# Feed-forward as seven block products in place of eight, with its hidden activations kept in DRAM

## The chip, the cores and the metric

One NeuronCore of a Trainium2 chip runs the whole program. The metric is the device time of one execution in microseconds; the median of three runs of the kernel before is 1933.07 us (1931.42 to 1933.79).

## The reference, cut to what matters

The input is x, two batches of 1024 rows (positions) by 32x32 = 1024 features, in fp32. Layer 0 normalises each row, runs a decaying scan over the rows, adds x, normalises again, and applies the feed-forward that the change rewrites. Layer 1 is made of four products with 512 channels, a small elementwise expression, a normalisation over the whole batch and a residual.

```python
fn = _ln(ssm_out, g_ffn, b_ffn).reshape(b, s, d * d)             # 1024 x 1024 per batch
h = jax.nn.gelu(fn @ W1 + bb1, approximate=False)                # 1024 x 4096
y = (h @ W2 + bb2).reshape(b, s, d, d)                           # 1024 x 1024
return ssm_out + y
# layer 1: t, p, g = Wt @ x, Wp @ x, Wg @ x (512 channels); z = Wz @ rbf(t, p, g); normalise; + x
```

## The kernel before

**Arithmetic.** TensorE (PE) multiplies fp32r values. To keep the precision of fp32, every operand is held as a high part (the value rounded by a copy to fp32r) and a low part (value minus high part), and each 128x128 by 128x512 product is three matmuls that accumulate in PSUM: high by high, high by low, low by high (`three`, lines 808 to 812). The high part of a weight slab is made by ScalarE (ACT, line 373), the low part by GpSimd (POOL, line 276), which reads the raw slab and the high part. The low part of a hidden tile is made by VectorE (DVE, line 555).

**Stages.** Per batch: row statistics, transposes, decay and scan (DVE, lines 568 to 633), second normalisation with transposes into `act_hi`/`act_lo` (lines 442 to 450, 662, 339, 907), the feed-forward, then the layer 1 stages G and P (`gp_tiles`), T (`t_tile`) and Z (line 999 on). In stages T and Z the first batch overlaps with the start of the second one. PSUM is two tensors of four 128x512 banks each, A and C.

**Feed-forward.** Eight rounds (`ff_round`) per batch, a hardware loop on every engine except for round 0. A round takes four 128-wide slabs of W1: eight tiles (four slabs by two column halves) of 8 x 3 = 24 matmuls into A; ACT turns each tile into GELU twice, once as fp32 (`part`, line 465) and once rounded (`hid_hi`, line 466); DVE makes `hid_lo`. Then eight row tiles by two halves by four slabs by three = 192 matmuls into C with the four slabs of W2, and DVE adds C into `acc` (line 695). The hidden activations never leave SBUF. A batch so has 3072 matmuls in its feed-forward, half for W1 and half for W2.

**What sets the order.** Each engine runs its own instruction stream in order, and waits on semaphores. SyncE (SP) issues all loads of slabs (512 KB each, line 177) into a ring of two `raw` buffers, each free when POOL has read it. DVE adds the bias `bb2` to `acc` in one burst of eight 128x1024 additions before the last round (line 711); both of their inputs lie in SBUF, while line 695 and line 748 read one input from PSUM.

## Time and profile before

| what | us |
|---|---|
| median of 3 runs | 1933.07 |
| span of the profiled execution, first to last instruction | 1928.7 |
| PE busy | 1837.0 |
| DVE busy | 569.6 |
| ACT busy | 484.7 |
| POOL busy | 475.4 |
| DMA moved, whole span | 111.39 MB |

The profiled execution gives the span alone, no time with what lies around it; the median stands 4.4 us above this span. Matmuls overlap in the pipeline, so that the spacing between their starts, not their duration, is what one of them costs. Some matmul records are missing, so counts of instructions are taken from the code.

### The profile page before, as it was taken

The page shows a single profiled execution, that of the slowest core. Times are in us where ns is not written, and L with a number is a line of the kernel's source. Part 1 is how long each engine was busy: PE and PEld are TensorE (multiplying, and loading weights), DVE is VectorE, ACT ScalarE, POOL GpSimd, SP SyncE. Part 2 cuts the span into 40 slices and gives each one's busy share as a digit, 9 for nine tenths or more (in the row PEclk, how much of TensorE's full clock was granted, in tenths as well). Part 3 has the DMA queues.
Part 4 walks back from the last instruction along what each step waited for, and adds up shares of the span by engine and source line. Part 5 has one row for each costly group of instructions (what it writes and reads, how often), then busy time and mean ns, then how long its engine had stood idle before and what let it go on. Part 6 is the DMA issues. An engine that isn't in the chain of part 4 may idle for free.

```text
span 1928.7 us, 20029 instructions
## 1 busy us (share of the span) xinstructions
PE 1837.0 (95%) x8268; PEld 1506.2 (78%) x8268; DVE 569.6 (30%) x666; ACT 484.7 (25%) x643; POOL 475.4 (25%) x265
## 2 busy tenths in 40 slices
PE   4699999999999999999977999999999999999995
PEld 2588888888888888888656888888888888888884
DVE  4932111111211152215488212121211112541144
ACT  4341211213131212112445120303122120321133
POOL 3541211202130221022227120213121120301122
PEclk9899999999999999999998999999999999999998
DMA  5020111102021111211124110102011120101112
GB/s 212 33 81 29 66 44 43 65 22 65 22 76 33 65 43 44 87 66 45 45 96 146 51 66 22 65 25 84 22 65 43 43 65 22 65 22 44 43 44 87
DMA packets 31236, 111.39 MB, mean 58 GB/s; under 512 B 4064, under 2 KB 4192, under 8 KB 31200
## 3 DMA queue, kind: packets, MB, share of 16 engines
q1 hardware_dynamic: 30672, 110.88, 16.8%
q8 instruction: 26, 0.43, 0.1%
q10 hardware_dynamic: 528, 0.00, 0.0%
q14 instruction: 10, 0.08, 0.0%
HBM read 102.48 MB, written 8.39 MB: 57 GB/s over the span
## 4 chain that ended last, share of the span: by engine, by line
PE 89%; DVE 7%; issue 1%; POOL 1%; ACT 1%; DMA 0%; SPq 0%; DVEq 0%; ACTq 0%; POOLq 0%
PE A L810 17%; PE A L812 17%; PE A L811 17%; PE C L812 12%; PE C L811 12%; PE C L810 12%; DVE hs L625 2%; DVE act_hi L662 1%; PE C L839 1%; PE C L849 1%; DVE st L568 1%; DVE acc L633 1%; DVE zsb L584 1%; POOL w_lo L276 1%; DVE xn L550 0%
## 5 line engine op out<-in xcount | busy, mean ns | idle before, releaser
L276 POOL TENSOR_TENSOR w_lo<-raw,w_hi 128x1024 fp32r<-128x1024 f32 x160 | 385.6, 2427 | 1361.6 <-ACT w_hi L373 1361.6
L810 PE MATMUL A<-act_hi,w_hi 128*128 128x512 f32 x1408 | 550.0, 391 | 5.6 <-DVE act_lo L555 4.6
L812 PE MATMUL A<-act_hi,w_lo 128*128 128x512 f32 x1408 | 548.3, 389 | 0.0
L811 PE MATMUL A<-act_lo,w_hi 128*128 128x512 f32 x1408 | 548.3, 389 | 0.0
L810 PE MATMUL C<-w_hi,hid_hi 128*128 128x512 f32 x1024 | 398.3, 389 | 0.0
L811 PE MATMUL C<-w_lo,hid_hi 128*128 128x512 f32 x1024 | 398.3, 389 | 0.0
L812 PE MATMUL C<-w_hi,hid_lo 128*128 128x512 f32 x1024 | 398.3, 389 | 0.0
L373 ACT ACTIVATE w_hi<-raw 128x1024 fp32r<-128x1024 f32 x160 | 162.5, 1057 | 656.9 <-PE C L812 564.5
L810 PEld LDWEIGHTS A<-act_hi,w_hi 128*128 128x128 f32 x1408 | 264.5, 188 | 60.9 <-issue 4.8
L695 DVE TENSOR_TENSOR acc<-C,acc 128x1024 f32<-128x1024 f32 x128 | 156.8, 1225 | 512.0 <-PE C L812 512.0
L812 PEld LDWEIGHTS A<-act_hi,w_lo 128*128 128x128 f32 x1408 | 264.6, 188 | 55.0
L811 PEld LDWEIGHTS A<-act_lo,w_hi 128*128 128x128 f32 x1408 | 264.7, 188 | 54.2
L555 DVE TENSOR_TENSOR hid_lo<-part,hid_hi 128x512 fp32r<-128x512 f32 x144 | 117.2, 818 | 555.5 <-ACT hid_hi L466 554.7
L811 PEld LDWEIGHTS C<-w_lo,hid_hi 128*128 128x128 f32 x1024 | 192.3, 188 | 39.9
L810 PEld LDWEIGHTS C<-w_hi,hid_hi 128*128 128x128 f32 x1024 | 192.3, 188 | 39.9
L812 PEld LDWEIGHTS C<-w_hi,hid_lo 128*128 128x128 f32 x1024 | 192.3, 188 | 39.8
L465 ACT ACTIVATE part<-A,b1g 128x512 f32<-128x512 f32 x128 | 88.2, 689 | 427.6 <-PE A L812 427.6
L466 ACT ACTIVATE hid_hi<-A,b1g 128x512 fp32r<-128x512 f32 x128 | 87.3, 682 | 0.0
L724 DVE CUSTOM_DVE_ANT_0 pg<-A,gsb 128x1024 f32<-128x1024 f32 x8 | 9.8, 1224 | 152.1 <-PE A L812 152.1
L810 PE MATMUL A<-hid_hi,w_hi 128*128 128x512 f32 x128 | 51.0, 399 | 0.4 <-DVE hid_lo L555 0.4
L812 PE MATMUL A<-hid_hi,w_lo 128*128 128x512 f32 x128 | 50.0, 391 | 0.0
L811 PE MATMUL A<-hid_lo,w_hi 128*128 128x512 f32 x128 | 49.9, 390 | 0.0
(109 smaller groups left out, 811.9 us busy)
## 6 DMA issues: line engine op xcount, KB each, us to landing
raw<-slabs SPq DMA_DIRECT2D x96, 512.0 KB, 3.2
raw<-w SPq DMA_DIRECT2D x64, 512.0 KB, 3.3
acc<-x SPq DMA_DIRECT2D x16, 512.0 KB, 12.7
out<-zsb SPq DMA_DIRECT2D x16, 512.0 KB, 3.1
...
spread_in<-spread SPq DMA_DIRECT2D x1, 512.0 KB, 11.1
```

The source lines that it names most:

```text
L276: nc.gpsimd.tensor_tensor(lo, raw[:, slot, :], hi.bitcast(F32), ALU.subtract).then_inc(sem["w_ready"], 1)
L373: nc.scalar.activation(dst, raw[:, slot, :], ACT.Copy).then_inc(sem["w_hi_ready"], 1)
L465: nc.scalar.activation(part[:, i % 4, :], A[:, i % 4, :], ACT.Gelu, bias=b1g[:, j:j + 1])
L466: nc.scalar.activation(hid_hi[:, j, n * HALF:(n + 1) * HALF], A[:, i % 4, :], ACT.Gelu, bias=b1g[:, j:j + 1]).then_inc(sem["gelu_parts"], 1)
L555: return nc.vector.tensor_tensor(dst[0], part[:, i % 4, :], dst[1].bitcast(F32), ALU.subtract)
L568: i = nc.vector.bn_stats(st6[:, st, h, :], src[:, st, h * HALF:(h + 1) * HALF])
L584: nc.vector.tensor_tensor(zsb[:, c, :], zsb[:, c, :], acc[b][:, c, :], ALU.add).then_inc(sem["add_dve"], 1)
L625: nc.vector.tensor_tensor_scan(hs[:, k, :], flat(pair(C if b else A, k)), hs[:, k, :], 0.0, ALU.mult, ALU.add)\
L695: nc.vector.tensor_tensor(acc[b][:, st, :], flat(pair(C, st)), acc[b][:, st, :], ALU.add)\
L810: nc.tensor.matmul(dst, hi, rhs_hi, start=first, stop=False)
L811: nc.tensor.matmul(dst, hi, rhs_lo, start=False, stop=False)
L812: return nc.tensor.matmul(dst, lo, rhs_hi, start=False, stop=last)
```

## The change

Both products of the feed-forward become products of 2x2 blocks, worked with seven block multiplications and extra additions (Winograd's form, `P1` to `P7`). The hidden activations are 1024 x 4096.

**First product (W1).** Slabs go in 16 pairs; per pair seven units, one for each of the seven products, a unit being 4 x 3 = 12 matmuls into one PSUM bank. The seven activation operands (blocks of the normalised input or sums of them: `s1_s2`, `s4_s3`) are made and split once per batch and stay in SBUF (`act_h`, `act_l`). The sums of weight blocks (`t1` to `t4`) are made by DVE per pair, in place in the raw slab. A unit's weight is then rounded by ACT (`high1`) into a ring of three, its low part made by POOL (`low1`). DVE combines the banks in five additions per pair, ACT applies GELU, and SP stores four 128x512 tiles per pair to the DRAM tensor `hidden`. The first two pairs are interleaved (`FIRST`), while the activation operands are still being made at steps 1 to 9.

**Second product (W2).** Four chunks of seven products of four units; a unit is again 4 x 3 = 12 matmuls, over four banks. A chunk is loaded as eight 1 MB transfers, four of W2 (`wq`) and four of `hidden` (`hq`). DVE makes the four weight sums (v1 to v4) and the four hidden sums (s1 to s4) for each of the chunk's four positions, in place. For each unit ACT makes the two high parts, POOL the low part of the weight (`low2`), DVE the low part of the hidden block (its own `low2`). All rings have three places. After each product DVE adds four banks into `acc` or `usum` (`take`).

**Beside it.** The residual `accp` is written to DRAM (`x_mid`) ahead of the feed-forward and read back into `acc` during it, as its room is needed; in the second batch SP issues the loads of the slabs of pair 1 behind these stores and behind all output stores of the first batch. The addition of `bb2` moves to POOL, one 128x1024 addition at every fourth step. All hardware loops are written out. Stages G, P, T and Z keep their matmuls; the first two tiles of G and P are ordered so that they start with the rows that are ready first.

```diff
+P1, P6, P2, P7, P5, P4, P3 = range(7)
+PRODUCTS = 7
+QA, QB, QC, QD = range(4)
+W_FROM = {P1: QA, P6: QA, P2: QC, P7: QB, P5: QA, P4: QC, P3: QD}
+H_FROM = {P1: QA, P6: QA, P2: QB, P7: QA, P5: QC, P4: QD, P3: QB}
+BANK = {P1: 0, P2: 0, P6: 1, P7: 2, P4: 2, P5: 3, P3: 3}
...
+PAIRS = W1_SLABS // 2
+UNITS = PAIRS * PRODUCTS
+FIRST = [(q, p) for p in (P1, P2, P6, P7, P5, P4, P3) for q in (0, 1)]
+ORDER = FIRST + [(q, p) for q in range(2, PAIRS) for p in range(PRODUCTS)]
...
+    x_mid = [nc.dram_tensor(f"x_mid{b}", (ST, P, ED), F32).ap() for b in range(B)]
+    hidden = [nc.dram_tensor(f"hidden{b}", (PAIRS, 4, P, HALF), F32).ap() for b in range(B)]
...
+    wr_h = at("wr_h", 152 * K, [P, RING, HALF], F32R)
...
+            def load_wq(c, w):
+                src = w2[2 * CP4 * c + w // 2:2 * CP4 * (c + 1):2, :, HALF * (w % 2):HALF * (w % 2) + HALF]
+                sp.dma_start(wq[c % 2][w][:], src.rearrange("q p c -> p q c")).then_inc(wq_in[c % 2][w], 16)
+            def load_hq(b, c, w):
+                src = hidden[b][CP4 * c:CP4 * (c + 1), w]
+                sp.dma_start(hq[c % 2][w][:], src.rearrange("q p c -> p q c")).then_inc(hq_in[c % 2][w], 16)
+            def store_h(b, q, w, name):
+                sp.wait_ge(sem[name], PAIRS * b + q + 1)
+                sp.dma_start(hidden[b][q, w], stage[q % 2][w][:]).then_inc(h_out[q % 2][w], 16)
...
+                for st in range(ST):
+                    sp.dma_start(x_mid[b][st], accp[b][:, st, :]).then_inc(sem["spilled"], 16)
...
+                for s in range(-2, UNITS + 1):
...
+                            sp.wait_ge(sem["w1l_ready"], f1_unit(b, q, p))
+                            load_f1(q + 2, int(p == P3))
...
+            def low2(b, u):
+
+                c, ph, p = u // (PRODUCTS * CP4), u // CP4 % PRODUCTS, u % CP4
+                pool.wait_ge(sem["w2h_ready"], UNITS * b + u + 1)
+                nc.gpsimd.tensor_tensor(wr_l[:, ring2(u), :], wq[c % 2][W_FROM[ph]][:, p, :],
+                                        wr_h[:, ring2(u), :].bitcast(F32), ALU.subtract).then_inc(sem["w2l_ready"], 1)
...
+                for s in range(1, UNITS + 1):
+                    if s == 3:
+                        for k in range(KH):
+                            low_act(b, P7, k)
+                    if s == 7:
+                        for k in range(KH):
+                            low_act(b, P4, k)
+                    if s + 2 < UNITS:
+                        low1(b, s + 2)
...
+                for s in range(1, UNITS + 1):
+                    for at_step, p in ((1, P6), (3, P7), (5, P5), (7, P4), (9, P3)):
+                        if s == at_step:
+                            for k in range(KH):
+                                high_act(b, p, k)
+                    if s + 2 < UNITS:
+                        high1(b, s + 2)
...
+                def t3(q):
+                    dve.wait_ge(f1_in[slot1(q)][0], f1_loaded(b, q))
+                    dve.wait_ge(f1_in[slot1(q)][1], f1_loaded(b, q))
+                    nc.vector.tensor_tensor(quad1(q, QB), quad1(q, QD), quad1(q, QB), ALU.subtract).then_inc(sem["t3_ready"], 1)
+                def t2(q):
+                    dve.wait_ge(sem["t3_ready"], PAIRS * b + q + 1)
+                    dve.wait_ge(sem["w1l_ready"], f1_unit(b, q, P1))
+                    nc.vector.tensor_tensor(quad1(q, QA), quad1(q, QB), quad1(q, QA), ALU.add).then_inc(sem["t2_ready"], 1)
...
+                def s1_s2(k):
+                    dve.wait_ge(sem["fn_parts"], max(fn_at(b, k, 1), fn_at(b, k + KH, 1)))
+                    nc.vector.tensor_tensor(fn_src(k, 1), fn_src(k, 1), fn_src(k + KH, 1), ALU.add).then_inc(sem["fs1_ready"], 1)
+                    dve.wait_ge(sem["fs1_ready"], KH * b + k + 1)
+                    dve.wait_ge(sem["fa_lo_dve"], fa_lo_at(b, P1, k)[1])
+                    nc.vector.tensor_tensor(fn_src(k, 0), fn_src(k, 1), fn_src(k, 0), ALU.subtract).then_inc(sem["fs2_ready"], 1)
...
+                for s in range(1, UNITS + 1):
+                    if s == 1:
+                        for k in range(KH):
+                            low_act(P6, k)
+                    elif s == 2:
+                        for k in range(KH):
+                            s4_s3(k)
+                    elif s == 5:
...
+                def s4_s3q(c, p):
+                    dve.wait_ge(hq_in[c % 2][QB], chunk_in(b, c))
+                    dve.wait_ge(sem["s2_ready"], in_pair(b, c, p))
+                    dve.wait_ge(sem["h2l_ready"], f2_unit(b, c, P2, p))
+                    t = hq[c % 2]
+                    nc.vector.tensor_tensor(t[QB][:, p, :], t[QB][:, p, :], t[QA][:, p, :], ALU.subtract)\
+                        .then_inc(sem["s4_ready"], 1)
+                    dve.wait_ge(sem["s4_ready"], in_pair(b, c, p))
+                    nc.vector.tensor_tensor(t[QA][:, p, :], t[QD][:, p, :], t[QA][:, p, :], ALU.subtract)\
+                        .then_inc(sem["s3q_ready"], 1)
...
+                def take(c, ph, st):
+
+                    n = c * PRODUCTS + ph
+                    bank = (A, C)[n % 2][:, st, :]
...
+                    if n == 0:
+                        nc.vector.tensor_copy(dst, bank).then_inc(sem["f2_added"], 1)
+                    else:
+                        nc.vector.tensor_tensor(dst, bank, dst, ALU.add).then_inc(sem["f2_added"], 1)
...
+                for s in range(UNITS):
+                    c, ph, p = s // (PRODUCTS * CP4), s // CP4 % PRODUCTS, s % CP4
+                    if s >= 1 and (s - 1) % CP4 == CP4 - 1:
+                        n = (s - 1) // CP4
+                        for st in range(2):
+                            take(n // PRODUCTS, n % PRODUCTS, st)
+                    if s >= 2 and (s - 2) % CP4 == CP4 - 1:
+                        n = (s - 2) // CP4
+                        for st in range(2, SH):
+                            take(n // PRODUCTS, n % PRODUCTS, st)
+                    if 1 <= s <= CP4:
+                        v3(0, s - 1)
+                        v2(0, s - 1)
+                    if 2 <= s <= CP4 + 1:
+                        s1(0, s - 2)
+                        s2(0, s - 2)
+                    if s + 1 < UNITS:
+                        c1, ph1, p1 = (s + 1) // (PRODUCTS * CP4), (s + 1) // CP4 % PRODUCTS, (s + 1) % CP4
+                        if ph1 == P1 and c1:
+                            v2(c1, p1)
+                            s2(c1, p1)
+                        elif ph1 == P2:
+                            s4_s3q(c1, p1)
+                        elif ph1 == P7:
+                            v4_v1(c1, p1)
+                    if s + 2 < UNITS:
+                        low2(s + 2)
+                    if c + 1 < CHUNKS:
+                        if ph == P4:
+                            v3(c + 1, p)
+                        elif ph == P3:
+                            s1(c + 1, p)
+                    else:
+                        if ph == P5 and p >= 1 and p < 3:
+                            for st in range(2 * (p - 1), 2 * p):
+                                x1_low(st, 0)
+                        elif ph == P3 and p in (2, 3):
+                            for st in range(SH + 2 * (p - 2), SH + 2 * (p - 2) + 2):
+                                x1_low(st, 1)
+                n = CHUNKS * PRODUCTS - 1
+                for st in range(SH):
+                    x1_low(SH + st, 0)
+                for st in range(SH):
+                    take(n // PRODUCTS, n % PRODUCTS, st)
...
+                for u in range(UNITS):
+                    n, p = u // CP4, u % CP4
+                    ph = n % PRODUCTS
...
+                    pe.wait_ge(sem["w2l_ready"], UNITS * b + u + 1)
+                    pe.wait_ge(sem["h2l_ready"], UNITS * b + u + 1)
+                    for st in range(SH):
+                        if p == 0 and n >= 2:
+                            pe.wait_ge(sem["f2_added"], f2_sum(b, n - 2, st))
+                        s = slice(st * P, (st + 1) * P)
+                        ins = three((A, C)[n % 2][:, st, :], hr_h[:, ring2(u), s], hr_l[:, ring2(u), s],
+                                    wr_h[:, ring2(u), :], wr_l[:, ring2(u), :], p == 0 and ph in (P1, P6, P7, P5),
+                                    p == CP4 - 1, ph in (P2, P4, P3))
+                        ins.then_inc(sem["f2_done"], 1)
```

## Rows read from the trace of the kernel before

**Rows 1.** The page: span, busy time by engine, chain by engine.
```profile
span 1928.7 us, 20029 instructions
...
PE 1837.0 (95%) x8268; PEld 1506.2 (78%) x8268; DVE 569.6 (30%) x666; ACT 484.7 (25%) x643; POOL 475.4 (25%) x265
...
PE 89%; DVE 7%; issue 1%; POOL 1%; ACT 1%; DMA 0%; SPq 0%; DVEq 0%; ACTq 0%; POOLq 0%
```
**Rows 2.** Windows: length; busy PE, PEld, DVE, ACT, POOL (count); clock; DMA share, GB/s.
```profile
880.00:965.00 85.00, 83.70 (x416) 62.45 (x415) 44.74 (x69) 34.80 (x48) 24.09 (x24) 1.00 0.15 47
113.00:788.00 675.00, 674.61 (x2976) 558.78 (x2977) 149.35 (x146) 143.84 (x192) 147.62 (x62) 1.00 0.15 48
1060.00:1731.00 671.00, 671.00 (x2962) 555.77 (x2962) 147.23 (x145) 141.36 (x187) 145.02 (x60) 1.00 0.14 48
```
**Rows 3.** Timeline, PE: start and duration in us; first and last matmuls around the feed-forward.
```profile
85.30 0.48 PE L810 MATMUL A<-act_hi,w_hi 128*128 128x512 f32 x1
...
787.88 0.39 PE L812 MATMUL C<-w_hi,hid_lo 128*128 128x512 f32 x1
788.10 0.39 PE L810 MATMUL A<-act_hi,w_hi 128*128 128x512 f32 x1
...
788.78 0.39 PE L810 MATMUL A<-act_hi,w_hi 128*128 128x512 f32 x1
```
**Rows 4.** Instruction groups by line, shapes apart: busy us, mean ns, idle before.
```profile
L509 ACT ACTIVATE hid_hi<-part 128x512 fp32r<-128x512 f32 x16 | 10.1, 632 | 0.5
L748 DVE TENSOR_TENSOR part<-A,part 128x512 f32<-128x512 f32 x16 | 11.1, 692 | 0.6
```
**Rows 5.** Queries by line: duration ns min/median/max.
```profile
L711 DVE TENSOR_TENSOR acc<-acc,bb_b x16: 1209/1212/3421, 702.7 to 1658.1; 128x1024 f32<-128x1024 f32 x16
...
L695 DVE TENSOR_TENSOR acc<-C,acc x128: 1224/1225/1225, 140.9 to 1731.6; 128x1024 f32<-128x1024 f32 x128
...
L450 ACT ACTIVATE part<-C,col x24: 768/778/784, 80.4 to 1039.0; 128x512 f32<-128x512 f32 x24
```
**Rows 6.** Timelines of DVE and POOL at 702 to 731 us.
```profile
702.70 15.54 DVE L711 TENSOR_TENSOR acc<-acc,bb_b 128x1024 f32<-128x1024 f32 x8 [0.21 <-DVE acc L695]
...
702.40 5.73 POOL L276 TENSOR_TENSOR w_lo<-raw,w_hi 128x1024 fp32r<-128x1024 f32 x2 [37.61 <-ACT w_hi L373]
714.52 5.97 POOL L276 TENSOR_TENSOR w_lo<-raw,w_hi 128x1024 fp32r<-128x1024 f32 x2 [6.39 <-ACT w_hi L373]
...
725.32 4.76 POOL L276 TENSOR_TENSOR w_lo<-raw,w_hi 128x1024 fp32r<-128x1024 f32 x2 [4.83 <-ACT w_hi L373]
```
**Rows 7.** Timelines of DVE and POOL at 1004 to 1028 us.
```profile
1003.99 2.36 DVE L633 TENSOR_TENSOR acc<-C,acc 128x1024 f32<-128x1024 f32 x2 [0.18 <-PE C L882]
...
1025.78 0.68 DVE L555 TENSOR_TENSOR act_lo<-part,act_hi 128x512 fp32r<-128x512 f32 x1
1026.38 1.76 DVE L550 TENSOR_SCALAR xn<-acc,mv,rstd 128x1024 f32<-128x1024 f32 x1
...
1020.01 4.96 POOL L306 TENSOR_TENSOR zsb<-zsb,acc 128x1024 f32<-128x1024 f32 x2
1025.93 1.65 POOL L339 TENSOR_TENSOR act_lo<-part,act_hi 128x512 fp32r<-128x512 f32 x1 [0.97 <-DVE act_hi L662]
```
**Rows 8.** Windows around the start of the second feed-forward.
```profile
1020.00:1025.00 5.00, 2.02 (x19) 1.78 (x17) 5.00 (x3) 1.19 (x2) 4.97 (x3) 1.00 1.01 404
...
1026.00:1030.00 4.00, 2.82 (x6) 1.70 (x6) 4.00 (x6) 1.55 (x2) 1.98 (x2) 0.58 1.05 339
```
**Rows 9.** Timeline, PE, second feed-forward: its first matmuls, and the first one behind it.
```profile
1026.60 0.69 PE L810 MATMUL A<-act_hi,w_hi 128*128 128x512 f32 x1 [4.58 <-DVE act_lo L555]
1027.09 0.63 PE L811 MATMUL A<-act_lo,w_hi 128*128 128x512 f32 x1
1027.51 0.63 PE L812 MATMUL A<-act_hi,w_lo 128*128 128x512 f32 x1
...
1731.42 0.39 PE L810 MATMUL A<-act_hi,w_hi 128*128 128x512 f32 x1
```

1005 lines of the change are left out of this document (657 added, 348 removed).

## The prediction

> **What bounds the kernel now.** I read the page first: PE is busy 95% of the span and carries 89% of the chain; VectorE, ScalarE and GpSimd are busy 25 to 30% [rows 1]. Then the windows of both feed-forwards: PE is idle 0.4 of 675 us and 0 of 671 us, at full granted clock [rows 2]. So the feed-forward costs its matmuls and nothing else, and every other engine has cover. What a matmul costs is the spacing of starts, not its duration of 389 ns: 788.10 to 788.78 us is three, 0.2267 us each [rows 3]. A batch's 3072 matmuls are then 696.4 us. From the first to the one behind the last the timeline shows 788.10 - 85.30 = 702.8 us in batch 0 [rows 3] and 1731.42 - 1026.60 = 704.8 us in batch 1 [rows 9]; the 6.4 and 8.4 us above are interleaved transposes and the wait for the first activation parts.
>
> **What is removed.** A product of 8 block products becomes 7. Per batch W1 has 16 pairs x 7 x 12 = 1344 matmuls for 1536, W2 has 4 x 7 x 4 x 12 = 1344 for 1536; over two batches 768 fewer, of the same shape: 768 x 0.2267 = **-174.1 us**. A unit (12 matmuls) lasts 2.72 us. Loops written out: PE in a stage without loops is busy 83.7 of 85 us, and across the looped feed-forward it lost 0.4 us [rows 2], so neither gain nor loss; 0. More increments: W2 now signals after every 3 matmuls, 896 times. In the trace the matmul that ends a tile and signals starts at 787.88 and the next at 788.10, no later than any other [rows 3]: 0. The Trainium skill ("TensorE: Matmul & The Clock Gate", "The cost: per-tile semaphore tail") puts about 26 ns on each increment of packed matmuls; by that rule the sum would be an estimated 24 us higher, where by the row it stays.
>
> **DMA.** Hidden tiles add 16.8 MB out and 16.8 MB in per batch, the residual 8.4 MB. In flow a chunk of 8 MB per 76 us, or a pair's 2 MB per 19 us, is some 110 GB/s, and the queues reach 404 GB/s when they have work [rows 8]. Hidden. The tightest place is the first chunk: 6 MB wanted within some 20 us of the last pair, 15 us at that rate. I take 1 us a batch, bounds 0 and 8 (if its 2 KB rows go at half that rate). In batch 1, 4 MB of residual and 4 MB of output go ahead of pair 1's slabs, on a queue where DVE's weight sums for that pair stand ahead of the activation sums. The residual is ready at 1006.4, the last output at 1025.0 [rows 7]; with the output's 2 us, and 1 MB of slabs behind it, these land around 1032, while unit 0 (interleaved with eight transposes from 1026.6 on) is still at work: no wait of its own.
>
> **First product, in flow.** Seven units are 19.0 us. VectorE has 4 sums and 5 bank additions of about 0.6 us, POOL seven low parts. A 128x512 operation of VectorE is 0.69 us, the next starting 0.60 us after it [rows 4, 7]; POOL's 128x1024 is 4.76 / 2 = 2.38 us undisturbed [rows 6], so 1.19 for 512. ACT has seven copies of 0.63 [rows 4] and five others. All below half; PE stays the bound. Cost 0. The burst of `bb2` leaves DVE for POOL, one 2.4 us piece per four units: also hidden.
>
> **First product, its start.** Before, 16 tiles were split; now 28, with 16 sums on VectorE, 12 low parts on POOL. In POOL's order at step 3 the four low parts of P7 stand ahead of `low1` of unit 5, and they wait for s3, which waits for s4, which waits for the parts of P2 and P6. Worked along the chain in batch 0: ACT starts at 80.4 and has 16 affine copies of 0.78 [rows 5] and 8 roundings of 0.6, to 97.7; two weight roundings and P6's four, 101.3; VectorE's last low part of P6, 101.9; eight sums of 0.6, 106.7, and two turns of POOL in between, 109.1; P7's last rounding and low part, 110.9; unit 5's low part, 112.1. Five units with the former overhead would have ended at 85.3 + 13.6 + 6.4 = 105.3: **+6.8** per batch, and I round to 7 for matmuls at the lower clock behind the gap (0.63 us long at a granted clock of 0.58 [rows 8, 9]). Batch 1 gives the same. Bounds 0 (the sums fit between the copies, as VectorE's casts did) and 15 (every exclusion on the chain). Two batches: **+14**.
>
> **Second product, in flow.** This is the step that decides. Per chunk (28 units, 76.2 us of PE) VectorE has 28 low parts, 32 sums and 28 bank additions; POOL 28 low parts. Busy alone that is 88 x 0.60 = 52.8 and 33.3 us. But they exclude each other. The eight `bb2` additions, both inputs in SBUF, take 1.21 or 3.42 us each [rows 5]: 15.54 us for 9.2 us of work, stretched by 6.3 us beside three POOL operations of 2.38 us [rows 6]; 88% of POOL's time is lost to VectorE. POOL in turn waits: 1.65 us for a 1.19 us operation [rows 7]. The additions out of PSUM never move, 1.224 to 1.225 us in 128 cases [rows 5]. So the 60 two-SBUF operations (36.0 us) and POOL's 33.3 us need 69.3 of 76.2 us one after the other, and the 28 bank additions (16.8) fit only where they run beside POOL. Full cover: 0. No cover at all: 36.0 + 16.8 + 33.3 + about 1.2 for sums that wait for their predecessor = 87.3, +11.1 per chunk.
> The phases differ. P1, P2 and P7 have two sums per unit: 1.8 + 0.15 + 1.19 + a bank addition of which half is covered 0.3 = 3.45 us a unit, 0.73 too long. P5 and P6 have none (2.1), P3 and P4 one (2.7). A ring of three gives slack: from PE's release to ready is ACT 1.3, POOL 1.2, about 2.5 of the 5.44 us, so 2.9 us. P2 and P7 are eight units in a row: 5.8 - 2.9 = 2.9 us of wait; P1 uses up 2.9 and P6 gives back. About 3 to 4 us a chunk, 28 in all, and in chunk 0 four operations a step at steps 2 to 4, 3.5 a batch: **+35**, bounds 0 and 89. I take it nearer the low end, since the overlap of a bank addition with POOL is free whenever it happens.
>
> **Ends.** The last bank additions, splits of x1 and first tiles of G: the order puts ready rows first, 1 us a batch, and the first chunk's 1: **+4**, bounds 0 and 12.
>
> **Sum** against the profiled span: 1928.7 - 174.1 + 14 + 35 + 4 = 1807.6; the median stands 4.4 us above that span: **1812 us**. Its own range is 1790 to 1840; the increments by the skill's rule would stay in it.
>
> **Rivals.**
> A, the cover holds: VectorE's bank additions fall on POOL's turns, the second product waits nowhere. For it: 69.3 is under 76.2, and the three-deep ring. Against: 88% loss above. 1928.7 - 174.1 + 10 + 0 + 2 + 4.4 = 1771, range 1760 to 1790. Chance 0.29.
> B, one after the other: VectorE and POOL never overlap. 1812 + 54 = 1866, range 1840 to 1890. For it: bank additions come in twos at the product's end, with all sums of the step behind them. Against: nothing orders them so. 0.14.
> C, slower than before: PE's short waits on the second product's ring bring the granted clock to its lower level (1.2 for 2.4 GHz). Place: the 2688 matmuls of W2. Price: 1027.51 - 1027.09 = 0.42 for 0.227 us at the lower level [rows 9], 0.20 more each. It passes 1933 when (1933 - 1812) / 0.20 = 605 of them, 23%, run so; at half of them 1812 + 269 = 2081. For it: the clock is 0.58 in the window from 1026 [rows 8], behind an idle time of PE. Against: that idle time was one piece of 4.58 us [rows 9], and the waits forecast here are some 0.7 us each. 0.05. The Trainium skill (same page, "HAM oscillation — how this bites in real kernels") warns of just this, a loop that waits in every tile and restarts slowly each time; by that rule rival C would hold.
> D, nothing gained: the waits of the second product eat the saving: 0.01 within 0.2% of before (about what a measurement can tell from no change).
>
> **Chances.** Forecast 0.51, A 0.29, B 0.14, C 0.05, D 0.01. Faster 0.94, same 0.01, slower 0.05. The range takes in A from its lowest and B up to the span where all bounds but one are reached: 1762 to 1880.
>
> **What would show it.** PE busy near 1665 us, matmul spacing 0.227. In the second product's windows PE idle 2 to 6 us per chunk, most of it where P2 and P7 run, ended by POOL's `low2` or VectorE's; VectorE busy above 80% there, its two-SBUF additions between 0.69 and 1.9 us and never below, bank additions at 0.69 throughout. PE without a wait in the first product behind unit 10, one gap of about 6 us at unit 5. Wrong if: PE waits for DMA or ScalarE; the second product's clock is below 1; spacing changes; or waits in the second product exceed 90 us.

## The result, and the profile after

The changed kernel takes **1889.85 us** (median of 4 runs, 1887.67 to 1891.08) beside 1933.43 us of the kernel before on the same chip: ratio 0.9776, 95% interval 0.9762 to 0.979. It is faster, but 78 us slower than forecast and outside the range. The profiled execution has a span of 1887.7 us, 2.2 under the median. First its page, to set beside [rows 1]:

```profile
span 1887.7 us, 20427 instructions
...
PE 1713.5 (91%) x7500; PEld 1377.1 (73%) x7500; DVE 1144.1 (61%) x1403; ACT 725.9 (38%) x1163; POOL 877.1 (46%) x633
...
PE 18%; DVE 6%; issue 2%; ACT 1%; POOL 0%; DVEq 0%; ACTq 0%
```

PE is busy 124 us less, but its share has fallen from 95% to 91%. The chain, followed back from the end, covers only 27% of the span here (98% before), so neither line says where the time goes. For that I cut the second product of batch 0 at the first matmul of each chunk (windows; columns as in [rows 2]):

```profile
410.58:507.15 96.57, 83.17 (x338) 65.17 (x336) 76.35 (x94) 32.91 (x57) 38.10 (x28) 0.95 0.58 211
507.15:588.23 81.08, 78.43 (x337) 62.35 (x336) 73.35 (x89) 32.32 (x56) 38.63 (x28) 1.00 0.30 104
588.23:669.34 81.11, 78.45 (x337) 62.36 (x336) 73.37 (x89) 32.32 (x56) 38.61 (x28) 1.00 0.05 19
669.34:761.27 91.93, 82.96 (x338) 64.96 (x336) 86.97 (x93) 38.13 (x66) 64.44 (x40) 0.94 0.04 12
```

A chunk's 336 matmuls need 76.2 us. The two chunks in the middle lose 4.9 each, the first one 20.4, the last one 15.8, and only these two have a clock below 1.00. Batch 1 shows the same (20.4, 4.9, 4.9, 16.9). The last chunk has 12 more GpSimd operations (40 beside 28).

Where PE waits (its timeline; in brackets the idle time and what ended it):

```profile
101.34 0.79 PE L1316 MATMUL A<-act_h,wr_h 128*128 128x512 f32 x1 [6.08 <-ACT upart L779]
116.79 0.49 PE L1316 MATMUL C<-act_h,wr_h 128*128 128x512 f32 x1 [4.42 <-POOL wr_l L486]
...
422.40 0.77 PE L1316 MATMUL A<-wr_h,hr_h 128*128 128x512 f32 x1 [6.22 <-DVE hr_l L1039]
422.96 0.63 PE L1317 MATMUL A<-wr_l,hr_h 128*128 128x512 f32 x1
423.39 0.63 PE L1318 MATMUL A<-wr_h,hr_l 128*128 128x512 f32 x1
...
566.47 0.39 PE L1316 MATMUL A<-wr_h,hr_h 128*128 128x512 f32 x1
...
577.35 0.39 PE L1316 MATMUL C<-wr_h,hr_h 128*128 128x512 f32 x1
...
716.55 0.47 PE L1316 MATMUL A<-wr_h,hr_h 128*128 128x512 f32 x1 [2.16 <-DVE hr_l L1039]
...
1015.51 0.79 PE L1316 MATMUL C<-act_h,wr_h 128*128 128x512 f32 x1 [3.48 <-POOL wr_l L486]
1028.33 0.79 PE L1316 MATMUL A<-act_h,wr_h 128*128 128x512 f32 x1 [7.33 <-ACT upart L779]
1043.79 0.76 PE L1316 MATMUL C<-act_h,wr_h 128*128 128x512 f32 x1 [5.35 <-POOL wr_l L486]
```

Three readings. From 566.47 to 577.35 us a whole product of 48 matmuls runs, 0.2267 us each, with an increment after every third: what was removed is worth its 174.1 us, and increments cost nothing. Behind a long wait matmuls start 0.43 us apart (422.96, 423.39): the lower clock level. In the feed-forward 119 starts follow at 0.40 to 0.45 us, 0.20 more than they need, so 23.8 us are clock lost behind waits. And both first products stop at the same two places, unit 2 and unit 5, of which one was forecast; batch 1 also stops at unit 1 (3.48 us).

Now the ledger. In each kernel I take the first matmul of each product: the distance to the next one less 48 x 0.2267 = 10.88 us is that product's **loss** (a first product's loss is the distance less 304.7, and contains what stood there before, 6.4 and 8.4 us). Changed kernel against forecast:

| term | forecast | measured |
|---|---|---|
| matmuls removed | -174.1 | -174.1 |
| first product, above before | +14 | 13.8 + 22.0 = +35.8 |
| second product, chunks 1 and 2 | 3.5 each | 4.9 each |
| second product, chunk 0 | 7 | 20.4 and 20.4 |
| second product, chunk 3 | 3.5 | 15.8 and 16.9 |
| the rest (start, between, behind) | +4 | +4.2 |

The second product so takes 93 us where 35 were forecast, and 1928.7 - 174.1 + 35.8 + 93.1 + 4.2 = 1887.7 is the span.

### The profile page after: what moved, and what is told of

The parts are those of the page before. It is cut to its first block and busy times, and to the rows that moved or that the text cites. A ratio compares the mean times of both kernels' runs of the same rounds, so it can differ in the third digit from the quotient of the medians.

```text
span 1887.7 us, 20427 instructions
## 1 busy us (share of the span) xinstructions
PE 1713.5 (91%) x7500; PEld 1377.1 (73%) x7500; DVE 1144.1 (61%) x1403; ACT 725.9 (38%) x1163; POOL 877.1 (46%) x633
## 5 line engine op out<-in xcount | busy, mean ns | idle before, releaser
L493 POOL TENSOR_TENSOR wr_l<-wq,wr_h 128x512 fp32r<-128x512 f32 x224 | 314.8, 1406 | 337.5 <-ACT wr_h L642 337.5
L486 POOL TENSOR_TENSOR wr_l<-raw,wr_h 128x512 fp32r<-128x512 f32 x224 | 307.1, 1375 | 284.9 <-ACT wr_h L628 284.8
L1039 DVE TENSOR_TENSOR hr_l<-hq,hr_h 128x512 fp32r<-128x512 f32 x224 | 261.0, 1171 | 78.1 <-ACT hr_h L656 78.0
L1316 PE MATMUL A<-wr_h,hr_h 128*128 128x512 f32 x448 | 181.2, 405 | 33.9 <-DVE hr_l L1039 28.4
L1316 PE MATMUL C<-wr_h,hr_h 128*128 128x512 f32 x448 | 180.6, 403 | 23.7 <-DVE hr_l L1039 17.2
L504 POOL TENSOR_TENSOR w_lo<-raw,w_hi 128x1024 fp32r<-128x1024 f32 x32 | 77.8, 2430 | 258.6 <-ACT w_hi L676 258.6
L1316 PE MATMUL A<-act_h,wr_h 128*128 128x512 f32 x448 | 177.6, 396 | 18.7 <-ACT upart L779 13.4
L1318 PE MATMUL A<-wr_h,hr_l 128*128 128x512 f32 x448 | 178.3, 398 | 0.0
L1316 PE MATMUL A<-act_hi,w_hi 128*128 128x512 f32 x384 | 149.6, 389 | 0.0
L1317 PE MATMUL A<-act_lo,w_hi 128*128 128x512 f32 x384 | 149.4, 389 | 0.0
L1318 PE MATMUL A<-act_hi,w_lo 128*128 128x512 f32 x384 | 149.4, 389 | 0.0
```

Source lines behind the costliest of these rows:

```text
L486: nc.gpsimd.tensor_tensor(wr_l[:, ring1(u), :], quad1(q, W_FROM[p]), wr_h[:, ring1(u), :].bitcast(F32), ALU.subtract).then_inc(sem["w1l_re ...
L493: nc.gpsimd.tensor_tensor(wr_l[:, ring2(u), :], wq[c % 2][W_FROM[ph]][:, p, :], wr_h[:, ring2(u), :].bitcast(F32), ALU.subtract).then_inc( ...
L504: nc.gpsimd.tensor_tensor(w1_lo[:, m % 2, :], raw1[:, m % 2, :], w1_hi[:, m % 2, :].bitcast(F32), ALU.subtract)\
L1039: nc.vector.tensor_tensor(hr_l[:, ring2(u), :], hq[c % 2][H_FROM[ph]][:, p, :], hr_h[:, ring2(u), :].bitcast(F32), ALU.subtract).then_inc( ...
L1316: nc.tensor.matmul(dst, hi, rhs_hi, start=first, stop=False, skip_group_check=onto)
L1317: nc.tensor.matmul(dst, hi, rhs_lo, start=False, stop=False, skip_group_check=onto)
```

## The experiments

My theory is that exclusion (an operation of VectorE and one of GpSimd that each read two operands from SBUF run one after the other, and not at once) is behind all of it but one piece, a store that waits behind loads. The rivals are named run by run. All times stand beside before's 1932 to 1934 us; e3, e5 and e9, which leave work out, ran once each. Losses in us; chunks are those of batch 0:

| kernel | time | first product, batch 0, 1 | chunk 0 | 1 | 2 | 3 |
|---|---|---|---|---|---|---|
| changed | 1889.85 | 20.2, 30.4 | 20.4 | 4.9 | 4.9 | 15.8 |
| e1 store first | 1877.04 | 20.2, 29.9 | 15.0 | 5.0 | 5.0 | 15.3 |
| e2 adds spread | 1883.67 | 20.4, 29.9 | 19.7 | 4.9 | 4.9 | 13.7 |
| e3 GpSimd narrow | 1829.51 | 20.7, 29.8 | 12.7 | 0.0 | 0.0 | 4.9 |
| e4 start order | 1888.96 | 20.8, 29.9 | 20.5 | 4.9 | 5.0 | 16.4 |
| e5 sums narrow | 1862.11 | 20.2, 30.4 | 7.1 | 5.0 | 4.9 | 16.9 |
| e6 v4, v1 later | 1871.65 | 20.2, 30.0 | 17.7 | 2.6 | 2.6 | 15.0 |
| e7 v3 early | 1871.35 | 20.2, 30.0 | 12.0 | 4.9 | 4.9 | 14.3 |
| e9 start fill | 1872.81 | 20.2, 15.8 | 20.7 | 5.0 | 4.9 | 16.9 |
| e8 all | 1846.69 | 20.2, 30.9 | 9.5 | 2.6 | 2.6 | 9.2 |
| e10 all, v2 early | 1845.48 | 20.7, 31.3 | 8.6 | 2.6 | 2.6 | 9.3 |
| e11 on VectorE | 1845.76 | 21.2, 29.0 | 9.3 | 2.6 | 2.6 | 10.6 |
| e12 sums later | 1848.77 | 19.5, 30.2 | 9.6 | 3.0 | 3.1 | 10.2 |
| e13 P1 later | 1832.22 | 20.2, 26.6 | 9.5 | 0.9 | 0.9 | 7.5 |

**Steady loss: does exclusion cause it?** The changed kernel, by source line (count: min/median/max ns), then VectorE and GpSimd in two steps of P7:

```profile
L1039 DVE TENSOR_TENSOR hr_l<-hq,hr_h x224: 674/1359/2812, 406.6 to 1683.4; 128x512 fp32r<-128x512 f32 x112
...
L1167 DVE TENSOR_TENSOR acc<-A,acc x80: 673/676/686, 464.0 to 1682.0; 128x512 f32<-128x512 f32 x80
...
L493 POOL TENSOR_TENSOR wr_l<-wq,wr_h x224: 1268/1295/1838, 406.1 to 1683.0; 128x512 fp32r<-128x512 f32 x112
```
```profile
546.29 1.59 DVE L1116 TENSOR_TENSOR wq<-wq,wq 128x512 f32<-128x512 f32 x1
547.91 0.69 DVE L1119 TENSOR_TENSOR wq<-wq,wq 128x512 f32<-128x512 f32 x1
548.52 0.68 DVE L1039 TENSOR_TENSOR hr_l<-hq,hr_h 128x512 fp32r<-128x512 f32 x1
549.12 1.28 DVE L1167 TENSOR_TENSOR acc<-C,acc 128x512 f32<-128x512 f32 x2
...
546.03 1.29 POOL L493 TENSOR_TENSOR wr_l<-wq,wr_h 128x512 fp32r<-128x512 f32 x1 [1.42 <-ACT wr_h L642]
549.12 1.29 POOL L493 TENSOR_TENSOR wr_l<-wq,wr_h 128x512 fp32r<-128x512 f32 x1 [1.79 <-ACT wr_h L642]
```

The sum at 546.29 starts just behind GpSimd's and takes 1.59 us for 0.68; the bank additions at 549.12 run beside GpSimd at 0.64 each. In chunks 1 and 2 VectorE's low part of the hidden block ends 0.5 to 5 us after GpSimd's of the same unit, in all 112 units, and the longer waits of PE end with it: PE waits for VectorE, which GpSimd holds up. e3 narrows GpSimd's operation from 512 to 8 columns, and so leaves out almost all of the weights' low parts:

```diff
-                nc.gpsimd.tensor_tensor(wr_l[:, ring2(u), :], wq[c % 2][W_FROM[ph]][:, p, :],
...
+                nc.gpsimd.tensor_tensor(wr_l[:, ring2(u), 0:8], wq[c % 2][W_FROM[ph]][:, p, 0:8],
...
```

> Leaves out the low part of W2's rounding in the second product but for 8 of 512 columns (GpSimd's subtraction is narrowed; the matmuls still read the buffer). Theory E (GpSimd's and VectorE's operations with two operands in SBUF shut each other out, and this makes the loss of 4.9 us per chunk in P1, P2 and P7): VectorE's low part of hidden has a median of 0.67 to 0.70 us and not 1.36, and chunks 1 and 2 lose 1 us or less; chunk 0 keeps at least 6 of its 20 us (the store's wait), chunk 3 half of its 16; the whole near 1889.9 - 16 - 2 x 8 - 2 x 8, 1835 to 1850. Rival T (VectorE alone is too slow in these phases: two sums, a low part and four bank additions at 0.68 us a piece are 4.8 us in a step of 2.72 us, in two steps of each phase): chunks 1 and 2 still lose 3 us or more each.

Measured: 1829.5 us, 5.5 under the lowest that I gave. By source line and by window, chunk 1:

```profile
L1039 DVE TENSOR_TENSOR hr_l<-hq,hr_h x224: 676/692/2627, 406.9 to 1623.3; 128x512 fp32r<-128x512 f32 x112
```
```profile
507.00:583.00 76.00, 76.00 (x337) 62.94 (x336) 55.34 (x89) 32.32 (x56) 8.55 (x29) 1.00 0.36 125
```

The low part is at 0.69 and PE does not wait once in the chunk, though VectorE has every operation it had. Rival T is out: VectorE alone is not too slow, exclusion makes the loss. Chunk 3 keeps 4.9 us, in P7 alone, where two additions a step on GpSimd go on (below), and chunk 0 keeps 12.7, which is something else.

**Is it the volume or the place?** e6, with v4 and v1 two steps later:

```diff
-                        elif ph1 == P7:
-                            v4_v1(c1, p1)
+                    if (ph == P7 and p) or (ph == P5 and p == 0):
+                        v4_v1(c, p - 1 if ph == P7 else 3)
```

> The two sums v4 and v1 of a pair are made one or two steps later than in the changed kernel (P7 steps 1 to 3 and P5 step 0, not P2 step 3 and P7 steps 0 to 2), which is still two steps ahead of P5's first use. Theory P (each step of P7 has 3 VectorE operations of 0.68 us and one GpSimd operation that shut each other out, beside two or four bank additions; the steps of P5 have slack): P7's loss of 2.3 us per chunk falls to 1.5 or less, P2's 0.8 to 0.3, six to eight chunks, so the whole falls by 6 to 12 us to about 1880. Rival L (the sums come too late for ScalarE's rounding two steps ahead): P5 or P7 loses 1 us more per chunk, and the whole rises by 3 to 10 us.

Measured 1871.65, ratio to before 0.9683 (0.9667 to 0.9699), 18 us below the changed kernel and 8 better than theory P said. P7's loss goes from 2.3 to 0.1 us in the middle chunks; in chunk 3 it falls from 9.6 to 4.0, but P5 there takes 6.6. Later sums fall into P5, which has none. e12, on e8 (below), does the same with the sums of P1 (from chunk 1 on) and P2, so that all six of v2, s2, s4, s3, v4 and v1 are made one step behind their unit:

```diff
-                    if s + 1 < UNITS:
-                        c1, ph1, p1 = (s + 1) // (PRODUCTS * CP4), (s + 1) // CP4 % PRODUCTS, (s + 1) % CP4
+                    if s:
+                        c1, ph1, p1 = (s - 1) // (PRODUCTS * CP4), (s - 1) // CP4 % PRODUCTS, (s - 1) % CP4
```

> As e8, with the sums v2 and s2 (from chunk 1 on) and s4 and s3 (all chunks) also made two steps later, as v4 and v1 already are: at most two steps ahead of their first use. Nothing is left out and no operation is added. Theory P (in P1 and P2 the loss of 1.6 and 0.8 us per chunk comes from two sums a step beginning in the very step in which the bank additions of the product before crowd the queue; products P6 and P5 have no sums, so later sums fall into slack, as in the run with v4 and v1 later, where P7's 2.3 us went to 0.1): P1 and P2 of chunks 1 to 3 lose 0.3 us or less each, 2.3 us a chunk in six chunks, P2 of chunk 0 0.5 and not 2.4, together 14 to 18 us: 1846.7 falls to 1828 to 1833. Rival L (the volume of locked time in P1, P6, P2 and P7 is what costs, wherever it lies: 16 products' worth of 3 x 0.61 + 1.07 = 2.90 us beside steps of 2.72): the loss only moves to P6 and P7, less than 5 us are won, and the whole stays above 1841.

Measured 1848.77, 2 us above e8, its base. Theory P fails by its own number: P1 and P2 lose 0.0, but P7 2.1 and P5 0.9 us. P2 and P7 lie side by side, and with their sums packed behind each other eight steps of two sums have no pause. Rival L described this half: the loss moved. So e13, again on e8, moves P1's sums alone, and in batch 1 also two of ScalarE's roundings, ahead of its last four copies:

```diff
+                    if s:
+                        c1, ph1, p1 = (s - 1) // (PRODUCTS * CP4), (s - 1) // CP4 % PRODUCTS, (s - 1) % CP4
                         if ph1 == P1 and c1:
                             v2(c1, p1)
                             s2(c1, p1)
...
+                    elif b and i == KT + 3:
+                        high_act(b, P2, KH - 1)
+                        act.wait_ge(sem["out_done"], 16 * ST * b)
+                        for u in range(1, RING):
+                            high1(b, u)
```

> As e8, with only v2 and s2 of chunks 1 to 3 two steps later (s4 and s3 stay where e8 has them), and in batch 1 ScalarE's roundings of units 1 and 2 ahead of its last four copies of normalised parts. Nothing is left out. Theory P2 (P1's sums fall into P6's free steps; P2 and P7 lie side by side and are full): P1 of chunks 1 to 3 loses 0.2 us or less and not 1.6, P2 0.8 and P7 0.1 as in e8, so 1.5 us in each of six chunks, 9 us; rival L (the volume is what costs): P1's loss shows up again in P6 or P2. Theory O (ScalarE's order): the gap of 4.5 us ahead of unit 1 of batch 1 goes to 2 or less; rival (the slab of pair 1 lands at the same moment): it stays above 3.5, or the copies that now wait stop TensorE instead. With both theories right the whole is 1846.7 - 9 - 3, 1833 to 1838; with neither, 1845 or above.

Measured **1832.22 us** (1830.67 to 1833.04), ratio to before 0.9483 (0.947 to 0.9495). It is 0.8 us under the range given, and both theories held. P1 loses 0.0, P2 still 0.8, P7 0.1; P6 took the sums over at no loss. The whole second product, window by batch:

```profile
410.40:733.85 323.45, 310.92 (x1346) 250.29 (x1344) 299.56 (x355) 136.19 (x235) 179.07 (x124) 1.00 0.26 94
1308.05:1630.87 322.82, 310.84 (x1346) 250.34 (x1344) 299.38 (x355) 136.21 (x235) 178.78 (x124) 1.00 0.26 94
```

18.7 and 18.1 us are left of 46.0 and 47.1, and the clock is 1.00 in both. Here the place decides: the same operations cost less where the neighbouring steps have slack.

**Chunk 0.** ScalarE, and SyncE's queue, in the changed kernel:

```profile
412.14 0.62 ACT L642 ACTIVATE wr_h<-wq 128x512 fp32r<-128x512 f32 x1
420.90 0.63 ACT L656 ACTIVATE hr_h<-hq 128x512 fp32r<-128x512 f32 x1 [8.14 <-DMA hidden<-stage]
```
```profile
401.72 1.49 SPq L318 DMA_DIRECT2D hq<-hidden  x2
403.26 2.48 SPq L314 DMA_DIRECT2D wq<-w  x1
405.84 1.13 SPq L318 DMA_DIRECT2D hq<-hidden  x1
407.19 4.23 SPq L322 DMA_DIRECT2D hidden<-stage  x1
```

ScalarE waits 8.14 us for a store, not for a load. The places that unit 2 takes in `hr_h` and `hr_l` are the room of the stage buffers of quadrants A and D of pair 15, so its rounding waits for both stores, and the store of quadrant D, issued at 407.19, stands behind the chunk's 8 MB. PE shows this as the wait at 422.40 "for VectorE", which waits for ScalarE. e1 turns the order around:

```diff
-                        if q == PAIRS - 1 and p in (P1, P6, P2, P7):
+                        if q == PAIRS - 1 and p in (P1, P6, P2, P5):
...
-                            sp.wait_ge(sem["f1_done"], f1_unit(b, q, p))
+                            sp.wait_ge(sem["f1_done"], f1_unit(b, q, P7 if p == P5 else p))
```

> Only SyncE's order is changed: the last two of the eight 1 MB loads of chunk 0 (quadrant C of W2 and quadrant B of hidden) are issued behind the store of quadrant D of pair 15 and not ahead of it. Theory Q (the first rounding of hidden into ring place 2 waits 8.1 us because that store stands in the DMA queues behind 8 MB of loads, 20 us at 392 GB/s, issued just ahead of it): 2 MB fewer stand ahead, 5 us, so that wait falls from 8.1 us to 3 or less, the loss of product P1 of chunk 0 (10.88 us of matmuls, took about 20.0 us in both batches) from 9.2 to 4 or less, and the whole comes out 8 to 12 us below the changed kernel's 1889.9, near 1880. Rival V (VectorE's four block sums a step are what chunk 0 waits for, and the store's wait lies beside them): P1's loss goes down by less than 2 us per batch, P6's up by as much, and the whole stays within 3 us of 1890.

Measured 1877.04, ratio 0.9709 (0.9693 to 0.9725); P1's loss 9.1 to 3.6 and 9.3 to 3.4, P6's 6.9 to 6.5. ScalarE in e1:

```profile
415.66 0.63 ACT L656 ACTIVATE hr_h<-hq 128x512 fp32r<-128x512 f32 x1 [2.67 <-DMA hidden<-stage]
...
423.84 0.63 ACT L656 ACTIVATE hr_h<-hq 128x512 fp32r<-128x512 f32 x1 [3.66 <-DVE hq L1133]
```

Theory Q holds: with 2 MB fewer ahead of it the store is done in time but for 2.67 us. The Trainium skill ("DMA: Bandwidth & Descriptors", "🔬 Queues, rings and completion order") states that each DMA engine takes descriptors in ring order; the trace agrees, with 8.14 us of wait behind 8 MB and 2.67 behind 6. The next wait is for VectorE's sums. Are these sums or the loads the limit? e5 makes chunk 0's sums 8 of 512 columns wide on e1's order, and so leaves out nearly all of them:

```diff
+                    w = slice(0, 8 if c == 0 else HALF)       # in v3, v2, s1, s2
```

> On the order of e1 (QD stored ahead of the last two loads), chunk 0's four block sums per pair (v3, v2, s1, s2) are made on 8 of 512 columns, so that chunk 0's products are not the right ones. Theory B (with the store out of the way, chunk 0 loses 3.5 us in P1 and 6.5 in P6 because VectorE makes four sums in each of steps 2 to 4, each 1.75 us while GpSimd subtracts): P1 and P6 of chunk 0 lose 1.5 us or less together, and the whole is 15 to 19 us below e1's 1877.0, near 1860. Rival R (chunk 0 waits for the 8 MB of loads themselves, which move at 392 GB/s until 430 us): P1 and P6 still lose 6 us or more together, and the whole stays above 1868.

Measured 1862.11: P1 and P6 lose 0.9 + 1.4 and 0.5 + 1.1 us, where e1 lost 10.1 and 9.9. Both are a little over the 1.5 expected; the loads come in time, and about 8 us per batch are the sums. e7, on e1's order, keeps them whole and makes v3 in the first product's last two steps:

```diff
-                        v3(0, s - 1)                          # steps 1 to 4
+                    if s >= UNITS - 1:                        # last two steps of the first product
+                        for j in range(2):
+                            v3(0, 2 * (s + 1 - UNITS) + j)
```

> On the order of e1, the first sum of chunk 0 (v3, four operations) is made in the last two steps of the first product and not in steps 1 to 4 of the second: three sums a step are left. Theory B (VectorE's sums are the limit there): P1 and P6 of chunk 0 lose 10 us together in e1, of which 4 sums x 1.2 to 1.75 us = 5 to 7 us go, in each batch; the whole falls from 1877.0 to 1864 to 1868. Rival R (the loads are the limit): less than 2 us are won per batch, or the last unit of the first product is stretched by what is won, and the whole stays above 1873.

Measured 1871.35 (ratio 0.968, 0.9663 to 0.9696), 5.7 us below e1 and less than the 9 to 13 expected: P1 and P6 fall from 10.1 to 7.2 and from 9.9 to 6.7, and the first product ends no later. That three sums a step in place of four are still too much in a row is the likely reason; no run shows it by itself.

**Chunk 3.** e2 spreads the twelve GpSimd additions from two per step to one:

```diff
-                    if c == CHUNKS - 1 and ph in (P2, P7) and (ph == P7 or p >= 2):
-                        for j in range(2):
+                    if c == CHUNKS - 1 and (ph in (P7, P5) or ph in (P2, P4) and p >= 2):
+                        for i in ({P2: p - 2, P7: 2 + p, P5: 6 + p, P4: 8 + p}[ph],):
```

> GpSimd's twelve additions of the shared sum in the last chunk are issued one per step over twelve steps (P2 steps 2 and 3, P7, P5, P4 steps 2 and 3) and not two per step over six (P2 steps 2 and 3, P7). Theory G (three GpSimd operations of 1.3 to 1.8 us each in a step of 2.72 us are more than fits, and that is the last chunk's loss of 15.6 and 16.7 us against 4.9 in the chunks before): product P7 of the last chunk loses 3 to 4 us and not 10, the chunk 6 to 8, the whole falls by 16 to 20 us to about 1872. Rival X (the loss comes from ScalarE's roundings of the next stage's inputs in the same steps, not from GpSimd): P7's loss stays at 8 or more and the whole falls by less than 5 us.

Measured 1883.67 (ratio 0.974, 0.9723 to 0.9756): 6 us, a third of what theory G said. P7 loses 5.3 us and not 9.6, but P4 now 4.0. What e2 ran into in P5:

```profile
728.71 1.74 POOL L493 TENSOR_TENSOR wr_l<-wq,wr_h 128x512 fp32r<-128x512 f32 x1
730.42 1.74 POOL L597 TENSOR_TENSOR acc<-acc,usum 128x512 f32<-128x512 f32 x1
732.12 1.75 POOL L493 TENSOR_TENSOR wr_l<-wq,wr_h 128x512 fp32r<-128x512 f32 x1
...
732.63 3.48 DVE L1171 TENSOR_TENSOR act_lo<-acc,act_hi 128x512 fp32r<-128x512 f32 x2
```

Both engines are full and take turns: each GpSimd operation starts 1.71 us behind the last, 0.61 of VectorE's and about 1.1 of its own, and a step of PE has 2.72 us. VectorE's low parts for the next stage (L1171) are the partner. e8 gives each of these its own step and joins e1, e6 and e7:

```diff
+ # GpSimd: P2 steps 2, 3: adds 0, 1; P7 0, 3: 2, 3; P5 1 to 3: 4 to 6; P4: 7 to 10; P3 0: 11
+ # GpSimd: low_l1 of slabs 0, 1 in P3 steps 1, 2 (was P4 0, 1)
+ # VectorE: x1_low(0 to 3, 0) in P5 step 3, P4 steps 0 to 2 (was two per step in P5 1, 2)
```

> All orders that helped together: QD stored ahead of the last loads, v3 of chunk 0 made early, v4 and v1 later; and in the last chunk the twelve additions of the shared sum at most one per step from P2 to P3, the two 1024-wide low parts of the next stage in P3 and not P4, and VectorE's four low parts of the next stage's input one per step. Nothing is left out. Theory G (the operations with two SBUF operands shut each other out, so that only their place against the matmuls matters): the gains add up, 12.8 + 5.7 + 18.2 us off 1889.9 makes 1853, and the last chunk's 15 us per batch fall to 4 to 7, another 16 to 22: 1832 to 1838. Rival H (the last chunk's volume itself is over what fits: 68 VectorE and 42 GpSimd operations with two SBUF operands, 68 x 0.61 + 42 x 1.07 = 86 us in 76 us of matmuls): the last chunk keeps 10 us or more per batch, and the whole stays at 1843 or above.

Measured 1846.69, ratio 0.9552 (0.9539 to 0.9565): the parts e1, e6 and e7 add up in chunks 0 to 2, which lose 31.4 us less over both batches, but chunk 3 keeps 9.2 and 9.9 us. The time is on rival H's side of the line, the chunk's loss just under its 10. (The counts in that text are off; the code has 60 and 44 in the chunk, as the next text says.) P4 and P3 of chunk 3, window in e8:

```profile
713.20:739.01 25.81, 23.65 (x98) 17.38 (x97) 25.81 (x22) 11.09 (x20) 25.81 (x16) 1.00 0.00 1
```

VectorE and GpSimd are both busy, or held, for all of the 25.81 us: there is no slack left in these two products to move anything into. e11 moves work from GpSimd to VectorE to lower the volume:

```diff
-nc.gpsimd.tensor_tensor(dst, dst, usum[:, st, :], ALU.add)     # chunk 3, 12 of them
+nc.vector.tensor_tensor(dst, dst, usum[:, st, :], ALU.add)
-        POOL_SPLITS = (P2, P7, P4)                             # first product's start
+        DVE_SPLITS = (P1, P6, P7, P5, P3)
```

> As e8, with the twelve additions of the shared sum in the last chunk and the four low parts of P7's left factor made by VectorE and not by GpSimd, at the same steps. Nothing is left out. Theory G (what counts is the summed time in which the two engines shut each other out, 0.61 us per VectorE and 1.07 us per GpSimd operation of 128x512 with two SBUF operands): the last chunk's 60 + 44 operations, 60 x 0.61 + 44 x 1.07 = 83.7 us, become 72 x 0.61 + 32 x 1.07 = 78.2 us beside 76.2 of matmuls, so its loss goes from 9.2 and 9.8 us to 4 to 5; the start of each first product loses 1 to 2 us less than 20.2 and 30.9; the whole 1846.7 - 11 - 3 = 1831 to 1836. Rival D (VectorE is now the full engine: 72 operations and 28 bank additions at 0.60 are 61 us, and they stand in one queue ahead of the low parts that TensorE needs): the last chunk still loses 8 us or more, and the whole is 1844 or above.

Measured 1845.76 (ratio 0.9543, 0.953 to 0.9556): no gain, chunk 3 loses 10.6 and 10.7. Theory G's rule of volume fails here, and rival D's number holds. Part of the reason can be read. P4 and P3 of chunk 3 (window), then GpSimd and VectorE in P3 of e11:

```profile
713.50:740.62 27.12, 24.46 (x99) 18.56 (x97) 27.12 (x34) 11.33 (x20) 14.24 (x8) 0.95 0.12 39
```
```profile
730.15 5.62 POOL L504 TENSOR_TENSOR w_lo<-raw,w_hi 128x1024 fp32r<-128x1024 f32 x2
```
```profile
730.66 2.89 DVE L1203 TENSOR_TENSOR acc<-acc,usum 128x512 f32<-128x512 f32 x1
```

GpSimd is now busy for 14.24 of 27.12 us, but VectorE for all of them, as rival D said. And a 1024-wide operation of GpSimd holds VectorE for 2.2 us at one stroke; PE then waits 2.6 us at 736.46, and P3 loses 4.6. A sum of locked times misses what stands behind the one that waits. How the other 6 us divide into volume and order stays open.

**The first product's start.** e4 moves what stood ahead in the two queues:

```diff
-                    for at_step, p in ((1, P6), (3, P7), ...): high_act ...   # ScalarE, ahead of high1
+ # ScalarE: high1(s + 2), then high_act; at step 1 high_act(P6) behind the copy of P1's bank
+ # GpSimd: low1(s + 2), then low_act(P7), low_act(P4)
```

> At the start of the first product ScalarE takes the next unit's weights and the copy of product P1's bank ahead of the four roundings of P6's left factor (step 1), and the next unit's weights ahead of P7's, P5's, P4's and P3's; GpSimd takes the next unit's low part ahead of P7's and P4's four. Theory O (order on the queues: the gap of 6.1 and 7.3 us at unit 2 is the copy standing behind roundings that wait for VectorE's sums; the gap of 4.4 and 5.4 us at unit 5 is unit 5's low part behind P7's four): both gaps shrink to 2 us or less, and the whole falls by 12 to 20 us. Rival S (VectorE and GpSimd have too much to do there whatever the order: sums, low parts, block sums of weights): the gap moves to units 4 to 7, and the whole falls by 6 us or less.

Measured 1888.96 (ratio 0.9764, 0.9748 to 0.978), no change from the changed kernel. The gap at unit 2 shrinks from 6.08 to 2.14 us and the one at unit 5 goes, but one of 7.57 stands at unit 6 in their place: rival S. That ScalarE waits for VectorE there can be read in the changed kernel; 100.72 is the copy that PE's unit 2 waits for:

```profile
98.33 0.63 ACT L666 ACTIVATE act_h<-fnf 128x512 fp32r<-128x512 f32 x1 [0.98 <-DVE fnf L1016]
99.66 0.63 ACT L666 ACTIVATE act_h<-fnf 128x512 fp32r<-128x512 f32 x1 [0.70 <-DVE fnf L1016]
...
100.72 0.58 ACT L779 ACTIVATE upart<-A 128x512 f32<-128x512 f32 x1
```

e9 replaces GpSimd's subtractions by fills in batch 1 alone:

```diff
+                if b:                                         # low_act, and low1 for u < 14
+                    pool.memset(act_l[p][:, k, :].bitcast(F32), 0.0)
```

> In batch 1 alone GpSimd's subtractions for the left factors' low parts (P2, P7, P4) and for the low parts of the first 14 units' weights are replaced by fills with zeros of the same 128x512 size, so those low parts are left out; batch 0 is as in the changed kernel and stands beside it in the same run. Theory S (the start is bound by the volume of operations of VectorE and GpSimd that read two SBUF operands and shut each other out: in the 30 us ahead of unit 6 some 26 of VectorE at 0.68 and 14 of GpSimd at 1.07 us): in batch 1 VectorE's operations take 0.69 us, the gaps of 7.7 and 5.5 us shrink to 3 or less together, and the first product of batch 1 loses 16 to 21 us and not 29.8. Rival W (the start is bound by the chain of single steps, ScalarE's roundings behind VectorE's sums, however fast each is): batch 1's loss stays at 26 us or more. In both, batch 0 loses 20.2.

Measured: batch 1's first product loses 15.8 us, 14.6 less than in the changed kernel, batch 0's 20.2 as ever. GpSimd and VectorE in e9:

```profile
1014.92 1.93 POOL L502 MEMSET act_l<- 128x512 f32 x4
```
```profile
1015.18 0.69 DVE L1019 TENSOR_TENSOR fnf<-fnf 128x512 f32<-128x512 f32 x1
1015.90 0.69 DVE L1022 TENSOR_TENSOR fnf<-fnf 128x512 f32<-128x512 f32 x1
1016.51 0.68 DVE L1019 TENSOR_TENSOR fnf<-fnf 128x512 f32<-128x512 f32 x1
```

Four fills pass while VectorE keeps to 0.69. Of the gaps at units 2 and 5 one of 3.17 us is left, a little over the 3 expected, and the loss is just under the range. Theory S holds in the main. A fill is also shorter than a subtraction (0.5 for 1.3 us), so part of the 14.6 us is GpSimd's own time and not exclusion; the run does not part the two. Batch 1's extra 10 us over batch 0 has one more piece, read in e13:

```profile
985.46 0.50 PE L1323 MATMUL C<-act_h,wr_h 128*128 128x512 f32 x1 [0.37 <-POOL wr_l L486]
998.29 0.79 PE L1323 MATMUL A<-act_h,wr_h 128*128 128x512 f32 x1 [9.82 <-ACT upart L781]
```

The wait at unit 1 (3.48 in the changed kernel) is 0.37: it was ScalarE's order, not the slab. Part comes back at unit 2 (9.82 for 7.33); 3.8 us of the 30.4 are won (4.3 of e8's 30.9).

**e10**, as e8 with chunk 0's v2 one step earlier and e4's start:

> As e8, and also chunk 0's sum v2 one step earlier (steps 0 to 3), and the first product's start in the order of e4. Theory G: P1 and P6 of chunk 0, which lose 6.7 to 7.2 us together with three sums in each of steps 2 to 4, lose 5 or less; e4's order changes nothing, as it did by itself (1889.0 beside 1889.9); so 2 to 4 us below e8 in all. Rival: the steps 0 and 1 are not free either (GpSimd's and VectorE's first low parts), and the time is that of e8 within 1.5 us.

Measured 1845.48 (ratio 0.9545, 0.9532 to 0.9558), 1.2 us from e8 and inside the spread of both: the rival's side.

## Why the prediction was wrong

- **Removed, unrolled, increments:** right. -174.1 us, 0.2267 us a matmul. The Trainium skill ("TensorE: Matmul & The Clock Gate", "The cost: per-tile semaphore tail") fits 26.3 ns per increment to the tail behind a packed group of small tiles. In this flow of full tiles no such cost shows: 16 increments lie within that spacing from 566.47 to 577.35.
- **DMA, "I take 1 us a batch":** failed. It asked when the loads arrive, which was fine (e5), and not what the loads do to the store behind them. That store frees the ring places of unit 2. Issuing it earlier took 5.5 us a batch off chunk 0 (6.4 off the whole), with 2.67 us of wait left (e1). The queue's order was in the code, and the room that both share too.
- **Second product in flow, 3.5 us a chunk:** right mechanism, in the phases with two sums a unit (P1 1.6, P2 0.8, P7 2.3 us; P6, P4, P3 at 0.1 or less, P5 0.1), mis-sized: 4.9. P1's loss is the one that the ring's slack was to cover. The rows of before gave the exclusion rightly; bank additions stayed at 0.676 us.
- **Chunk 0, 3.5 us a batch for four operations a step:** mis-sized. The sums cost about 8 us a batch (e5); the prediction gives no sum for its 3.5.
- **Chunk 3:** failed, by omission. The twelve additions on GpSimd and the next stage's low parts were in the diff and in no term; "ends" counted only what comes behind the last matmul, and that was right. It cost 12.3 and 13.4 us over the 3.5 forecast, nearly as much as chunk 0 (13.4 and 13.4 over its 7, the store's wait among them). Orders alone brought it to 7.5 (e13); how the rest divides stays open.
- **The first product's start, +7 a batch:** failed; 13.8 and 22.0. I followed one chain to unit 5 (forecast to start at 112.1, it starts at 116.79) and missed that ScalarE's copy of P1's bank stands behind four roundings which wait for VectorE, at unit 2; that exclusion stretches such a chain, with some 26 + 14 operations of two SBUF operands in 30 us; and "batch 1 gives the same", where it lost 8 us more.
- **The clock:** forecast at 1.00 in the second product, 0.95 and 0.94 in chunks 0 and 3. Rival C's mechanism exists, behind each wait of 3.48 us and more and some of about 2, not behind those of 0.8 to 1.1 that the middle chunks have; 119 starts ran at the lower level (23.8 us), far from its 605. It multiplies the other misses: in e13, with the long waits of the second product gone, 36 are left. The Trainium skill (same page, "HAM oscillation — how this bites in real kernels") describes a loop whose wait in every tile is longer than its compute, and which restarts slowly each time. The prediction left that condition out when it tied rival C to the page. The trace agrees in that a long wait is followed by slow matmuls; in chunks 1 and 2, where PE's waits are 1.1 us or less, the clock stayed at 1.00.
- **Rivals:** the time lies in B's range (1840 to 1890), but for another reason: bank additions ran beside GpSimd, and in the middle chunks the loss was 4.9 us and not 11.1.
- **Its own signs of being wrong:** two showed. PE waited for ScalarE (6.08 us at 101.34), and the clock was below 1.00 in chunks 0 and 3. The third is close: the second product lost 93 us where waits above 90 were the sign, but some 14 of them are slow starts and not waits.
